# Half of the value projection of a transformer layer made inside attention, as 16 more chains between the query and key projections

### What does this kernel compute?

```python
def _L0_attn_ref(inputs, Wq, Wk, Wv, Wo, rel_emb):
    ...
    q = split_heads(inputs @ Wq)
    k = split_heads(inputs @ Wk)
    v = split_heads(inputs @ Wv)
    position_bias = compute_bias(rel_emb, qlen, qlen)
    scores = jnp.einsum('bnqd,bnkd->bnqk', q, k) + position_bias
    attn = jax.nn.softmax(scores, axis=-1)
    hidden = jnp.einsum('bnqk,bnkd->bnqd', attn, v)
    ...
    return hidden @ Wo

def _L0_ffn_ref(x, w1, w2):
    ...
    h = jax.nn.gelu(_bitlinear(x, w1), approximate=False)
    return _bitlinear(h, w2)

x = x + _L0_attn_ref(_layernorm(x, axis=-1), L0_attn_Wq, ...)
x = x + _L0_ffn_ref(_layernorm(x, axis=-1), L0_ffn_w1, L0_ffn_w2)
```

### Which lines change?

Values of heads 0 to 7 stay in the front part. Those of heads 8 to 15 become 16 chains of attention, each making 256 rows for four heads, put between the chains of queries and keys: 72 chains. A chain takes 11 steps instead of 15, and a chain begins every 6 steps instead of every 8: of each 6 steps two have one pair of matmuls, three have two, and one has none, as CHUNKS says. A value chain works with 256 columns, so it has twice as many matmuls and weight loads as one of queries or keys. DVE copies it to vt and scales it into vd before its bank is free. The load of wv is split in two, the second half behind other loads. In the front part 12 weight sums are made instead of 18, and the others follow in attention 4 in 7 of the steps without a near tile instead of 1 in 2.

```diff
-SUMS_AT = {t: 2 if t in (3, 7, 9, 13) else 1 for t in range(2, NT)}
+SUMS_AT = {t: 1 for t in range(4, NT)}
-W_SUM = {W_STEPS[2 * (c - N_PRO)]: c for c in range(N_PRO, N_CH)}
+W_SUM = {W_STEPS[7 * (c - N_PRO) // 4]: c for c in range(N_PRO, N_CH)}
...
-PJ = 8 + 64 * (HP - 1) + 7
+CHAINS = []
+for _hp in range(1, HP):
+    _v = {1: (0, 0, 0, 0, 0, 0, 0, 1), 2: (0, 0, 1, 0, 0, 1, 0, 1), 3: (0, 0, 1, 0, 0, 1, 0, 1),
+          4: (0, 0, 0, 1, 0, 0, 0, 1), 5: (0, 0, 1, 0, 0, 1, 0, 1), 6: (0, 0, 1, 0, 0, 1, 0, 2)
+          }.get(_hp, (0,) * 8)
+    for _g in range(8):
+        CHAINS.append(("qk", _hp, _g))
+        for _ in range(_v[_g]):
+            _k = sum(_c[0] == "v" for _c in CHAINS)
+            CHAINS.append(("v", 2 + _k // 8, _k % 8))
...
+CHAIN_END = 10
+CHUNKS = {0: (0,), 1: (0, 1), 2: (1,), 3: (2, 3), 4: (2, 3), 6: (4,), 7: (4, 5), 8: (5,),
+          9: (6, 7), 10: (6, 7)}
+LAST_CHAIN = 6 * (len(CHAINS) - 1) + CHAIN_END
+def chain_steps(i):
+    i = min(i, LAST_CHAIN)
+    return i + 1 - (i + 1) // 6
...
+                def load_wv(e):
+                    for k in range(4):
+                        G.dma_start(out=wv[e][:, 2 * k:2 * k + 2, :],
+                                    in_=wv_in[:, 2 * k:2 * k + 2, 512 * e:512 * (e + 1)]
+                                    ).then_inc(wv_loaded[e], 16)
...
                 def values(b, tt):
...
-                    for e in range(2):
...
+                    for dc in range(8):
+                        mm = T.matmul(bank[2 + tt % 4], ln1T[:, dc, 128 * tt:128 * (tt + 1)],
+                                      wv[0][:, dc, :], start=(dc == 0), stop=(dc == 7))
+                    mm.then_inc(v_mm, 1)
...
+                        table(0)
                         for t in range(8, NT):
                             values(0, t)
-                            if t == 9:
-                                table(0)
-                            if t == 13:
-                                table(1)
+                        table(1)
...
-                    def project_pair(i):
...
-                            for m in [r // 2] + [7] * (i % 16 == 3):
-                                mm = T.matmul(bank[6 + lane], wqk[hp % 2][rows64, w, m, :],
...
+                    def chain_pair(i):
+                        if i % 6 == 5 or i > LAST_CHAIN:
                             return
+                        T.wait_ge(pj_mm, PJ * b + 8 + chain_steps(i - 1))
                         for lane in range(2):
+                            n = (i - 6 * lane) // 12 * 2 + lane
+                            if not 0 <= n < len(CHAINS) or i - 6 * n > CHAIN_END:
                                 continue
+                            r = i - 6 * n
+                            kind, u, v = CHAINS[n]
                             half = (i + lane) % 2
+                            rows64 = slice(64 * half, 64 * (half + 1))
                             if r == 0:
...
+                                T.wait_ge(pj_copied, PC * b + 8 + n - 1)
+                            for m in CHUNKS[r]:
+                                if kind == "qk":
+                                    w, tg = projection_of(u, v)
+                                    mm = T.matmul(bank[6 + lane], wqk[u % 2][rows64, w, m, :],
+                                                  ln1T[rows64, m, 512 * tg:512 * (tg + 1)],
...
+                                    continue
+                                tile, m0 = m // 4, 2 * (m % 4)
+                                tt, cols = 2 * v + tile, slice(256 * tile, 256 * (tile + 1))
+                                for mv in (m0, m0 + 1):
+                                    mm = T.matmul(bank[6 + lane][:, cols],
+                                                  ln1T[rows64, mv, 128 * tt:128 * (tt + 1)],
+                                                  wv[1][rows64, mv, 256 * (u - 2):256 * (u - 1)],
...
+                            if k % 2 == 0 and qg == 0 and hp in (4, 6):
+                                T.wait_ge(pj_copied, chain_copied(b, "v", hp // 2, kt // 2))
...
+                    def copy_chain(n):
+                        kind, u, v = CHAINS[n]
+                        if kind == "qk":
+                            copy_projection(u, v, n % 2)
+                            return
+                        V.wait_ge(pj_mm, chain_made(b, n))
+                        values = bank[6 + n % 2].rearrange("p (t h c) -> p t h c", t=2, c=64)
+                        heads = slice(4 * VW * u, 4 * VW * (u + 1))
+                        V.tensor_copy(
+                            vt[:, 2 * v:2 * v + 2, heads].rearrange(
+                                "p t (h c) -> p t h c", c=VW)[:, :, :, 0:64], values)
+                        V.tensor_tensor(
+                            out=vd[:, 2 * v:2 * v + 2, heads].rearrange(
+                                "p t (h c) -> p t h c", c=VW)[:, :, :, 0:64],
+                            in0=values,
+                            in1=farratio[:, 4 * u:4 * (u + 1)].unsqueeze(1).unsqueeze(3
+                                ).to_broadcast([128, 2, 4, 64]), op=ALU.mult
+                            ).then_inc(pj_copied, 1)
...
-                        if i % 8 == 5 and 0 <= (i - 13) // 8 < 8 * (HP - 1):
-                            copy_projection((i - 13) // 64 + 1, (i - 13) // 8 % 8)
+                        if i % 6 == 3 and 0 <= (i - 9) // 6 < len(CHAINS):
+                            copy_chain((i - 9) // 6)
```

More of the change, by code:

```diff
@@ L142 @@
 W_STEPS = [i for i in range(4, UNITS) if not is_near(i)]
-SUMS_AT = {t: 2 if t in (3, 7, 9, 13) else 1 for t in range(2, NT)}
+SUMS_AT = {t: 1 for t in range(4, NT)}
 N_PRO = sum(SUMS_AT.values())
-W_SUM = {W_STEPS[2 * (c - N_PRO)]: c for c in range(N_PRO, N_CH)}
-W_TOTAL = W_STEPS[2 * (N_CH - N_PRO) + 2]
-W_THR = W_STEPS[2 * (N_CH - N_PRO) + 14]
-W_FIRST = 2 * (N_CH - N_PRO) + 16
+W_SUM = {W_STEPS[7 * (c - N_PRO) // 4]: c for c in range(N_PRO, N_CH)}
+W_TOTAL = W_STEPS[7 * (N_CH - N_PRO) // 4 + 2]
+W_THR = W_STEPS[7 * (N_CH - N_PRO) // 4 + 14]
+W_FIRST = 7 * (N_CH - N_PRO) // 4 + 16
 W_NEG = {W_STEPS[W_FIRST + 8 * (c // 3) + (0, 3, 6)[c % 3]]: c for c in range(N_CH)}
@@ L169, with chain_made, chain_copied @@
 OUT_LEFT = N_STEPS - OUT_STEP - 9 * (EARLY - 1) - 4
-PJ = 8 + 64 * (HP - 1) + 7
+CHAINS = []
[8 more added lines that the diff above has]
+            CHAINS.append(("v", 2 + _k // 8, _k % 8))
+CHAIN_OF = {c: n for n, c in enumerate(CHAINS)}
+CHAIN_END = 10
[5 more added lines that the diff above has]
+    return i + 1 - (i + 1) // 6
+for _n, (_kind, _u, _v) in enumerate(CHAINS):
+    if _kind == "qk":
+        assert 6 * _n + CHAIN_END >= 64 * (_u - 1) - 1 and 6 * _n + 9 < 64 * _u
+assert sum(_c[0] == "v" for _c in CHAINS) == 16
+PJ = 8 + chain_steps(LAST_CHAIN)
+PC = 8 + len(CHAINS)
+def chain_made(b, n):
+    return PJ * b + 8 + chain_steps(6 * n + CHAIN_END)
 def projected(b, hp, g):
-    return PJ * b + (g + 1 if hp == 0 else 8 + 64 * (hp - 1) + 8 * g + 15)
+    return PJ * b + g + 1 if hp == 0 else chain_made(b, CHAIN_OF["qk", hp, g])
+def chain_copied(b, *chain):
+    return PC * b + 8 + CHAIN_OF[chain] + 1
 QUANT_AT = []
@@ L315, in build_nc @@
             sb("pad_vt", [128, NT, N_HEADS * VW], BF16, lay)
-            wv = sb("wv", [128, 8, D], BF16, lay)
+            sb("pad_wv", [128, 8, D], BF16, lay)
+            wv = [sb(f"wv{i}", [128, 8, 512], BF16, lay) for i in range(2)]
         xl_first = [wch[0], wch[1], wch[2], xl[0], xl[1], hm[0], hm[1], z]
@@ L345, in build_nc @@
         ln1T_loaded = [sem(f"ln1T_loaded{i}") for i in range(4)]
-        wv_loaded = sem("wv_loaded")
+        wv_loaded = [sem(f"wv_loaded{i}") for i in range(2)]
         wo_loaded = sem("wo_loaded")
@@ L548, in _ @@
                             ).then_inc(wqk_loaded[0], 16)
-                for dc in range(8):
-                    G.dma_start(out=wv[:, dc, :], in_=wv_in[:, dc, :]).then_inc(wv_loaded, 16)
+                def load_wv(e):
[3 more added lines that the diff above has]
+                                    ).then_inc(wv_loaded[e], 16)
+                load_wv(0)
                 G.wait_ge(g_copied, 1)
@@ L561, in _ @@
                             ).then_inc(wqk_loaded[1], 16)
+                load_wv(1)
                 def normalize(q):
@@ L664, in _ @@
                             G.wait_ge(f1_mm, 8 * NT * (b + 1))
-                            for dc in range(8):
-                                G.dma_start(out=wv[:, dc, :], in_=wv_in[:, dc, :]
-                                            ).then_inc(wv_loaded, 16)
+                            load_wv(0)
                         if t >= 2:
@@ L733, in values @@
                         T.wait_ge(ln1T_loaded[tt // 4], 16 * b)
-                    for e in range(2):
[L735 to L748, removed]
+                    n = NT * b + tt
+                    if tt >= 4:
+                        T.wait_ge(v_copied, n - 3)
+                        T.wait_ge(v_scaled, n - 3)
```

(87 more changed lines are left out.)

12 lines of the change are left out of this document (1 added, 11 removed).

### Where does the old version spend its time?

The page is one execution under the profiler, slowest core; times in us unless marked ns, Lnnn a source line. Parts: engine busy times, 40 slices in busy tenths (PEclk is TensorE's granted clock), DMA queues, the critical chain, the costliest instruction groups (busy, mean ns, idle before and its releaser), DMA issues.

```text
span 2285.2 us, 44222 instructions; the slowest of 8 cores (2260.6 to 2285.2 us)
## 1 busy us (share of the span) xinstructions
PE 2178.7 (95%) x14192; PEld 1089.4 (48%) x14234; DVE 1256.3 (55%) x2489; ACT 1471.4 (64%) x1542; POOL 433.6 (19%) x586
## 2 busy tenths in 40 slices
PE   4899999999988999999999999999998899999997
PEld 2456555555453444444444555555554444444443
DVE  5556768888457778885323233333234875556431
ACT  4469999999974333333313999999999443333331
POOL 1002232323412111111110122222222211111000
PEclk9888999999999999999999999999999999999999
DMA  9366647766557456655570011011114744444332
GB/s 230 116 179 188 186 119 178 176 194 189 111 143 174 114 148 174 167 145 136 115 156 1 20 29 25 21 25 30 25 28 119 189 129 120 102 120 111 88 78 70
DMA packets 267577, 266.78 MB, mean 117 GB/s; under 512 B 196528, under 2 KB 217440, under 8 KB 267104
## 3 DMA queue, kind: packets, MB, share of 16 engines
q1 hardware_dynamic: 228096, 147.50, 27.2%
q0 software_dynamic: 38448, 114.98, 18.1%
q10 hardware_dynamic: 816, 1.47, 0.2%
HBM read 184.48 MB, written 47.69 MB: 102 GB/s over the span
## 4 chain that ended last, share of the span: by engine, by line
PE 69%; ACT 14%; issue 6%; DMA 4%; DVE 4%; DVEq 2%; POOL 1%; ACTq 0%; SPq 0%; POOLq 0%
PE PS L952 19%; PE PS L968 17%; ACT ew L1067 13%; PE PS L917 11%; PE PS L833 7%; PE PS L745 5%; PE PS L859 5%; PE PS L814 3%; DMA wv<-wv_in 1%; PE PS L764 1%; DVEq L1289 1%; DMA recB<-rec_dram 1%; DMA rec_dram<-rec 1%; PE PS L883 1%; DVE amax L1399 0%
## 5 line engine op out<-in xcount | busy, mean ns | idle before, releaser
L1067 ACT ACTIVATE ew<-PS,shiftc 128x1024 bf16<-128x1024 f32 x1024 | 1039.8, 1155 | 22.1 <-PE PS L833 21.4
L1077 ACT ACTIVATE h<-PS,zeroc,sxc 128x512 bf16<-128x512 f32 x256 | 197.3, 776 | 458.3 <-PE PS L968 458.0
L968 PE MATMUL PS<-w1q,xqT 128*128 128x512 fp8e4 x2048 | 451.3, 381 | 17.3 <-ACT h L1077 17.3
L833 PE MATMUL PS<-qT,kT 64*128 64x512 bf16 x2048 | 434.1, 385 | 22.7 <-ACT ew L1067 21.5
L952 PE MATMUL PS<-w2q,hqT 128*128 128x512 fp8e4 x2048 | 446.6, 379 | 0.0
L917 PE MATMUL PS<-ew,vt 64*65 64x512 bf16 (+3 forms) x2560 | 412.4, 347 | 2.1 <-DVE oTu L1246 1.3
L859 PE MATMUL PS<-ln1T,wqk 64*128 64x512 bf16 x1792 | 389.9, 382 | 0.1
L917 PE MATMUL PS<-ew,vd 64*65 64x512 bf16 (+3 forms) x2304 | 367.9, 346 | 4.3 <-DVE ew L1355 3.8
L1355 DVE TENSOR_TENSOR ew<-ew,tab 128x436 bf16<-128x436 bf16 (+2 forms) x352 | 154.9, 443 | 318.7 <-ACT ew L1067 313.0
L968 PEld LDWEIGHTS PS<-w1q,xqT 128*128 128x128 bf16 x2048 | 200.9, 98 | 262.5 <-issue 24.1
L952 PEld LDWEIGHTS PS<-w2q,hqT 128*128 128x128 bf16 x2048 | 200.3, 98 | 241.7
(11 more groups left out here) (113 smaller groups left out, 1458.8 us busy)
## 6 DMA issues: line engine op xcount, KB each, us to landing
wch<-w1t_in SPq DMA_DIRECT2D x64, 512.0 KB, 5.2
wch<-w2t_in SPq DMA_DIRECT2D x64, 512.0 KB, 4.7
xo<-x_in POOLq DMA_DIRECT2D x32, 512.0 KB, 5.5
x_dram<-xo POOLq DMA_DIRECT2D x32, 512.0 KB, 3.4
xr<-x_dram POOLq DMA_DIRECT2D x64, 256.0 KB, 4.2
y_out<-xr POOLq DMA_DIRECT2D x64, 256.0 KB, 6.3
recB<-rec_dram POOLq DMA_DIRECT2D x62, 256.0 KB, 3.7
wqk<-wqk_in POOLq DMA_DIRECT2D x16, 512.0 KB, 7.8
```

The costliest lines, as they stand in the source:

```text
L833: mm = T.matmul(bank[2 * (i % 2) + a], kT[hp % 2][64 * a:64 * (a + 1), 128 * kt:128 * (kt + 1)], qT[hp % 2][64 * a:64 * (a + 1), 512 * qg: ...
L968: mm = T.matmul(bank[hg % 4], xqT[:, dc, 128 * t:128 * (t + 1)], w1q[:, hg, dc, :], start=(dc == 0), stop=(dc == 7))
L1067: S.activation(out=ew[i % NEW].rearrange("p a c -> p (a c)"), in_=PS[:, 1024 * (i % 2):1024 * (i % 2 + 1)], func=AF.Exp, bias=shiftc, scal ...
L1077: S.activation(out=h[n % 2][:, 512 * hg:512 * (hg + 1)], in_=bank[hg % 4], func=AF.Gelu, bias=zeroc, scale=sxc[:, n:n + 1]).then_inc(f1_ge ...
```

### What were the times without the change?

| what | value |
|---|---|
| time, median of 3 runs | 2273.51 us |
| profiled execution, its own time | 2286.75 us |
| its span on the slowest core (0) | 2285.2 us |
| spans of the 8 cores | 2260.6 to 2285.2 us |
| busy on the slowest core | PE 2178.7, ACT 1471.4, DVE 1256.3 us |
| granted clock, 200 to 700 us | 0.98 |
| first and last value matmul of the first front part | 47.4 and about 142 us |
| value matmuls of the second front part | 1179.87 to 1235.07 us |
| exponential (L1067): busy, idle before it | 1039.8 us in 1024, 22.1 us |

### What did the forecast say?

The value matmuls were taken to bound the front parts and ScalarE attention, TensorE limiting low-clock steps of the first batch; 28 + 34 us removed, 8 + 10 + 7 given back, 37 us net: 2237 us, 2208 to 2266 8 times in 10.

### What happened to the run time?

New time over old: 1.0084, so slower.

The kernel became slower: 2295.19 us median of 5 runs against 2280.59 us median of 5 of the kernel before, a ratio of 1.0084 (95% interval 1.0050 to 1.0118). 2237 us had been predicted. The page after is of core 6, span 2296.5 us.

A forecast was written before the change was run, and what follows sets the result against it.

The forecast's parts named there:

- Removed in front, 28 us in the second batch and 34 in the first: Ahead of each attention, half of a batch's 256 value matmuls leave: 128 x 0.219 = 28 us and 128 x 0.266 = 34 us.
- Attention still fits under ScalarE's pace, barely, at about 0.94 us a step: In attention at full clock, TensorE's 4.33 pairs a step, about 0.94 us and some more, stay under ScalarE's 1.007 us.
- 8 us given back in the second batch, for uneven steps and for banks 6 and 7, freed after two operations instead of one: Second attention: 8 us lost to uneven steps and banks that a value chain frees only after two DVE operations.
- 10 us for the low clock and 7 for a fuller DVE in the first batch: First attention: 110 to 125 TensorE-limited steps at clock 0.81 cost about 10 us; DVE's weight sums and rounding perhaps 7.
- The strongest way to the other side, TensorE setting every step at 0.1 us more, 2301 us: Both attentions, 448 steps: TensorE, not ScalarE, sets each step, up to 0.1 us more, 90 us against 62; no own chance.

### Why was the prediction wrong?

A gain of 37 us was forecast, and the kernel lost 14.6. The sum removed 62 us in front of the two attentions and gave back 25 inside them; measured were 52.1 and 72.1.

The main cause, which decided the sign, is a meeting of two DVE operations that the new period of the chains brought about. Chains begun every 6 steps instead of every 8 put the copy of a chain on the same step as the eviction of the value banks (the copy of attention's finished sums out of PSUM) nine times in an attention; before, they never met. The copy stood second, behind an eviction that waits for a later value block and then takes 1.28 us, and TensorE waited up to 1.9 us for the bank that a plain copy empties. With only the order of the two exchanged, the second attention fell from 550.2 to 533.9 us, 16.3 of the 25.8 that it had lost, and the first from 576.3 to 561.8; the kernel went from 1.0084 to 0.9970 of the kernel before, each run beside it in its own series. That is 23 to 31 of the 72.1 us, since kernels with the meetings in place, run beside the one with the exchange, had a first attention of 568 to 569 us. The larger part of the 72.1 us has other causes, which are shown in part only.

Point by point:

- *Removed in front, 28 us in the second batch and 34 in the first.* Right in kind, somewhat too large: the gap ahead of the second attention shrank by 22.6 us and the way to the first exponential by 29.5. In the second batch the rest is a collision that was not thought of: the half of wv that was split off is loaded beside the last rows of the feed-forward part, and a load of xr took 12.2 us on the chain. With that load of wv moved into attention the gap shrank by 27.7 us, the 28 of the sum.
- *Attention still fits under ScalarE's pace, barely, at about 0.94 us a step.* As a mean this held: the starts of matmuls in three neighbouring steps after give 0.94 (an estimate). But ScalarE had been taken as 96% busy, from a window that runs on behind the end of attention. In 400 us inside it, core 4, ScalarE was busy for 399.96 before, so a delay beyond what its two buffers of scores hide is lost. Narrowing the added value matmuls from 256 to 32 columns changed the second attention by 1.2 us only, so it was not their columns that cost; their number and their weight loads were left as they were, and no run priced those.
- *8 us given back in the second batch, for uneven steps and for banks 6 and 7, freed after two operations instead of one.* This is the step that failed. The banks were the right place and the reason was wrong: giving a bank back after the first operation left the second attention at 550.0 us, while the order against the eviction was worth 16.3. The loss was 25.8, three times what was allowed. The sum had compared mean work per step and had not laid the new steps of the copies beside the steps of everything else on DVE's queue.
- *10 us for the low clock and 7 for a fuller DVE in the first batch.* This failed too and is the larger miss: 46.3 us were lost, of which the meetings are 7 to 14.5. The clock had been taken from a core that was not typical. A granted clock of 0.81 this deep in attention belonged to the two slowest cores of the trace before, 0 and 1; core 6 of the same execution had 1.00 (first and second line, cores 0 and 6 of the kernel before), and in the kernel after core 0 has 1.00 there (third line). After, the clock is low at attention's very start instead, 0.50 on core 4 while TensorE is busy for 10.74 of 17 us and ScalarE makes 7 exponentials (fourth line), and in short stretches behind some of the meetings.

```profile
150.00:175.00 25.00, 25.00 (x209) 16.52 (x207) 13.19 (x19) 23.95 (x24) 0.55 (x1) 0.81 0.60 167
```

```profile
150.00:175.00 25.00, 24.61 (x211) 12.94 (x210) 16.12 (x25) 25.00 (x27) 2.75 (x5) 1.00 0.56 169
```

```profile
150.00:175.00 25.00, 23.26 (x227) 14.66 (x225) 16.98 (x28) 24.00 (x25) 5.37 (x7) 1.00 0.72 200
```

```profile
104.10:121.10 17.00, 10.74 (x43) 4.02 (x45) 8.44 (x10) 7.58 (x7) 0.00 (x0) 0.50 0.96 253
```

- *What the first attention lost besides.* Its first 64 exponentials took 79.0 us instead of 65.3 (medians of 8 cores), 13.7 of the 46.3 us. There DVE stands for 14.3 and 10.5 us on the chain of core 4, waiting for weight chunks to sum, since the front part is over before they have come; the scaled values, the first multiplication by the bias table and with them the first value matmuls come behind. That this is the cause is read from the trace, not shown: moving the load of the second half of wv alone left waits of 12.4 and 10.3 us.
- *The strongest way to the other side, TensorE setting every step at 0.1 us more, 2301 us.* The time of 2295.19 us came out near it, for another reason. TensorE was idle more, not less: 379.31 us busy in 400 of the second attention against 392.58 before, core 4.

What a meeting costs: ScalarE's only reserve is the two buffers of scores, and with no slack in its pace it does not win back what it loses. Take the 16 steps around a meeting in the second attention, nine meetings on each of 8 cores, against the kernel before, which made 64 exponentials in 64.5 us, 1.008 a step. In 48 of the 72 meetings ScalarE lost 1.66 us (mean). In the other 24 the granted clock also fell to 0.50 at TensorE's wait, and the loss was 3.16 us. With the copy first the same steps lost 0.47 us, and no stretch of low clock is left among the steps with chains of the second attention on any core, as there is none before. Nine meetings come to some 15 us by this (an estimate), of which the clock is some 4.5. One of the 24 on core 4 after: TensorE had waited 1.90 us until 1465.91, the clock is 0.50 in the window (first fence), and ScalarE waits 1.50 us and then 1.02 once more (second fence).

```profile
1466.00:1469.40 3.40, 3.40 (x18) 1.83 (x19) 0.06 (x1) 1.39 (x2) 3.28 (x4) 0.50 0.56 55
```

```profile
1466.99 1.11 ACT L1125 ACTIVATE ew<-PS,shiftc 128x1024 bf16<-128x1024 f32 x1 [1.50 <-PE PS L880]
1469.13 7.55 ACT L1125 ACTIVATE ew<-PS,shiftc 128x1024 bf16<-128x1024 f32 x7 [1.02 <-PE PS L880]
```

Short waits cost nothing that shows: in the kernel with the exchange eight waits of TensorE of at most 0.5 us were left in the second attention of core 4, and with the bank given back early and wv loaded late as well they were gone, without gain (536.2 us against 533.2).

DVE's part agrees with the Trainium skill, "PSUM — Partial Sum Buffer", section "Engine vs sequencer instructions", which says that VectorE's queue is strictly first in, first out. In the trace of the kernel after a copy to kT starts at 1369.23 us, right behind an eviction of 1.28 us, though the last matmuls of its own bank were over at 1367.20.

What stays open: with the exchange, the bank given back early and the late load of wv together the kernel is at 0.9934, and its two attentions still take 29.5 and 11.8 us more than before. In the second attention the remaining loss is spread over the steps with chains: 16 steps without a meeting lose 0.32 us each time against the kernel before, with either order of copy and eviction, and the last 64 exponentials, after the last chain, took 72.5 us after and 72.3 before. TensorE's bursts of five pairs in a step and the doubled weight loads of the value chains are candidates there; in the first attention DVE's weight work and the waits for weight chunks are others. No run told them apart.

### What carries over to other kernels?

When the period of a software pipeline is changed, solve for the steps on which the new period meets every other periodic task on the same in-order engine, and put the task whose data are ready first. Averages per step hide this: here nine meetings of 1.8 us in an attention decided the sign of the result. Read an engine's slack from a window that lies inside the stage: one that ran on past its end showed 96% where there was no slack. And work that is moved off the front of a stage takes the cover off the loads that ran under it, so the loads belong in the sum.

### What did the runs show of the hardware?

Matmuls on 64 of the 128 rows with 256 columns and a weight load each kept pace, in the step shown, with such matmuls of 512 columns. In this step of the kernel after (timeline, core 6) four value matmuls and two of queries and keys start from 1342.10 us on, and the next score matmuls at 1342.54: 0.44 us, the time of two pairs of 512 columns (five such pairs took 1.08 us in neighbouring steps).

```profile
1342.10 0.27 PE L918 MATMUL PS<-wv,ln1T 64*128 64x256 bf16 x1
1342.11 0.39 PE L909 MATMUL PS<-ln1T,wqk 64*128 64x512 bf16 x1
1342.21 0.38 PE L918 MATMUL PS<-wv,ln1T 64*128 64x256 bf16 x2
1342.33 0.38 PE L909 MATMUL PS<-ln1T,wqk 64*128 64x512 bf16 x1
1342.43 0.27 PE L918 MATMUL PS<-wv,ln1T 64*128 64x256 bf16 x1
1342.54 0.39 PE L880 MATMUL PS<-qT,kT 64*128 64x512 bf16 x2
```

A wait of TensorE can cost twice, by itself and by the clock behind it. Where the copy of a chain met the eviction in the kernel after, the time lost was 1.66 us at a granted clock of 1.00 and 3.16 us where the clock fell (means of 48 and 24 meetings). The granted clock was 0.50 (1.2 GHz) from 1466.0 to 1469.4 us on core 4, right behind a wait of 1.90 us, and 18 matmuls fell into that window; in the next one of the same length, at 1.00, there were 34.
